# The experts' second matmuls behind the next round's heads, and one PSUM bank for the head loop's layer norm, q, k and v

**Profiler page.** One profiled execution on the slowest core, in us unless ns is written; L12 is line 12 of the kernel. 1 busy time (PEld: TensorE's weight loads), 2 busy tenths in 40 slices (PEclk: granted clock), 3 DMA queues, 4 the chain that ended last, 5 costly groups with the idle time before them and its releaser, 6 DMA issues. The chain is left out here.

```text
span 5890.1 us, 138166 instructions
## 1 busy us (share of the span) xinstructions
PE 4969.5 (84%) x51650; PEld 3767.1 (64%) x51650; DVE 2852.7 (48%) x5184; ACT 2793.9 (47%) x5234; POOL 1605.6 (27%) x3310
## 2 busy tenths in 40 slices
PE   4788888888888888888888888888678998899666
PEld 3566666666666666666666666666468888788555
DVE  2344444444444444444444444444366666666355
ACT  2455555554555555555555555555433333333233
POOL 1233333333333333333333333332321111211000
PEclk6687788787788788878778878877755555555666
DMA  3343343344344334434434433433232222321221
GB/s 60 39 51 62 50 57 64 49 58 63 49 54 67 49 52 56 62 50 55 65 49 52 67 51 52 62 56 44 68 77 60 60 60 60 69 62 28 66 69 60
DMA packets 727163, 336.33 MB, mean 57 GB/s; under 512 B 580572, under 2 KB 665652, under 8 KB 725452
## 3 DMA queue, kind: packets, MB, share of 16 engines
q1 hardware_dynamic: 726860, 331.79, 35.1%
HBM read 197.34 MB, written 134.25 MB: 56 GB/s over the span
## 5 line engine op out<-in xcount | busy, mean ns | idle before, releaser
L1039 DVE TENSOR_TENSOR hs<-gl,P 128x544 f32<-128x544 f32 x512 | 369.4, 721 | 1129.7 <-ACT gl L842 799.0
L1015 DVE TENSOR_REDUCE nmx<-P 91x3 f32<-91x816 f32 x512 | 513.2, 1002 | 629.7 <-PE P L508 517.4
L549 PE MATMUL P<-hs,w_s 128*128 128x272 f32 x2048 | 575.2, 404 | 55.9 <-DVE hs L1039 55.9
L542 PE MATMUL P<-x,w_s 128*128 128x272 f32 x2048 | 581.5, 407 | 15.8 <-ACT gl L842 15.8
L508 PE MATMUL P<-ks,qs 96*91 96x136 bf16 (+1 forms) x3072 | 390.7, 286 | 241.1 <-DMA ks<-qk_d 171.0
L508 PEld LDWEIGHTS P<-ks,qs 96*91 96x91 bf16 (+1 forms) x3072 | 311.5, 168 | 289.3 <-DMA ks<-qk_d 168.8
L523 PE MATMUL P<-qs,ks 99*91 99x136 bf16 (+1 forms) x3072 | 391.7, 286 | 120.4 <-ACT pT L860 120.3
L842 ACT ACTIVATE gl<-P,vec_s 128x272 f32<-128x272 f32 x1024 | 436.4, 487 | 103.6 <-PE P L542 99.3
L860 ACT ACTIVATE pT<-P 91x816 f32<-91x816 f32 x512 | 433.7, 847 | 107.6 <-PE P L523 99.9
L549 PEld LDWEIGHTS P<-hs,w_s 128*128 128x128 f32 x2048 | 391.9, 197 | 143.7 <-DVE hs L1039 69.5
L542 PEld LDWEIGHTS P<-x,w_s 128*128 128x128 f32 x2048 | 366.5, 191 | 171.1 <-issue 61.2
(11 more groups left out here) (202 smaller groups left out, 9491.5 us busy)
## 6 DMA issues: line engine op xcount, KB each, us to landing
kin<-feat_d SPq DMA_DIRECT2D x68, 768.0 KB, 8.9
feat_d<-feat SPq DMA_DIRECT2D x128, 318.5 KB
xb<-in_x SPq DMA_DIRECT2D x64, 429.0 KB, 3.4
qk_d<-parts SPq DMA_DIRECT2D x512, 51.0 KB, 6.9
qs<-qk_d SPq DMA_DIRECT2D x384, 68.0 KB, 2.3
ks<-qk_d SPq DMA_DIRECT2D x384, 68.0 KB, 2.3
feat_d<-feat SPq DMA_DIRECT2D x64, 315.0 KB
rd<-read_d SPq DMA_DIRECT2D x192, 45.5 KB
```

The source lines that it names most:

```text
L542: last = mm(P[:, 2 * (e % 2) + k, 0:L], w1_s[:, e, k * D:(k + 1) * D], x2[:, p, :], start=True, stop=True)
L549: last = mm(P[:, 5, 0:L], w2_s[:, e, k, :], hs[:, e % 2, k, :], start=False, stop=(e == E1 - 1 and k == 1))
L1015: V.tensor_reduce(nmx[:, h % 2, :], P[0:RT, 0:2, 0:3 * HALF].rearrange("p a (t c) -> p t a c", t=3), AX.XY, ALU.max, negate=True).then_inc ...
L1039: V.tensor_tensor(hs[:, e % 2, :, :], gl[:, e % 2, :, :], P[:, 4, 0:L].unsqueeze(1).to_broadcast([128, 2, L]), ALU.mult)\
```

**Old kernel.**

| | before |
|---|---|
| time, median of 3 runs | 5886.72 us (5877.22 to 5890.28) |
| the profiled execution | 5892.25 us, span 5890.1 us |
| TensorE matmuls (PE) busy | 4969.5 us, 84% of the span |
| TensorE weight loads (PEld) busy | 3767.1 us, 64% |
| VectorE (DVE) busy | 2852.7 us, 48% |
| ScalarE (ACT) busy | 2793.9 us, 47% |
| GpSimd (POOL) busy | 1605.6 us, 27% |
| granted TensorE clock, mean of the span | 0.736 of full speed |
| packets of transfers | 727163, 336.33 MB |

**Task.**

```python
h = concat(tokenize(x), txt)                       # (64, 272, 128)
n = layernorm(h)
q, k, v = n @ Wq.T + bq, n @ Wk.T + bk, n @ Wv.T + bv        # 8 heads of 16
ctx = softmax(q @ k.T / 4) @ v
h1 = h + layernorm(ctx @ Wo.T + bo + n) * gamma + beta
x2 = layernorm(h1)
comb = softmax(x2 @ Wr.T + br), kept where it is among the token's two largest
hid[e] = gelu(x2 @ W1[e] + b1[e])                  # 128 -> 256, for all 8 experts
h2 = h1 + sum_e comb[e] * (hid[e] @ W2[e] + b2[e])           # 256 -> 128
```

**Patch.**

`down` leaves the expert loop: the products with the gates are kept for all 8 experts (`hs` grows from 2 to 8 slots), and the next round multiplies one of them behind each head, into bank 7, with the bias matmuls ahead of the first. GpSimd copies h1 into `h2` at the start of that round, and VectorE adds the sum behind the head loop; h2 is stored one round later. The gates' broadcast alternates between banks 4 and 5. To free bank 7, the two halves of the head loop's layer norm go one after the other through bank 6, as do q, k and v. The rest of the change is the semaphores and helper signatures that go with this.

```diff
         gl = sb("gl", [128, 2, 2, L])
-        hs = sb("hs", [128, 2, 2, L])
+        hs = sb("hs", [128, E1, 2, L])
...
             def tokens(b):
                 pe.wait_ge(x_in, (b + 1) * 16)
                 if known(b, 1):
-                    pe.wait_ge(k_out, b)
+                    pe.wait_ge(h0_ready, b)
...
-                elif k == 2 and which:
-                    if there(i + 1):
-                        pe.wait_ge(h0_ready, i + 2)
-                        pe.wait_ge(text_ready, i + 2)
-                        last = mean(1, h0[:, 1 - p, :])
+                elif k == 1 and there(i + 1):
+                    pe.wait_ge(h0_ready, i + 2)
+                    pe.wait_ge(text_ready, i + 2)
                     if there(i - 1):
                         pe.wait_ge(y1_ready, i)
-                        last = mean(0, y1[:, :])
-                    last.then_inc(ln_a.mean_mm, 1)
+                    mean(6, h0[:, 1 - p, :]).then_inc(token_mean_mm, 1)
+                elif k == 3 and there(i - 1):
+                    pe.wait_ge(y1_ready, i)
+                    if there(i + 1):
+                        pe.wait_ge(token_centred, i + 2)
+                    mean(6, y1[:, :]).then_inc(ln_a.mean_mm, 1)
...
-                elif k == 9 and which:
-                    spread(ln_a, i + 1, which)
+                elif k == 8 and there(i + 1):
+                    pe.wait_ge(ln_a.diag_ready, i + 2)
+                    spread(1, 6).then_inc(token_bc_mm, 1)
+                elif k == 9 and there(i - 1):
+                    pe.wait_ge(ln_a.diag_ready, i + 2)
+                    if there(i + 1):
+                        pe.wait_ge(xn1_ready, i + 2)
+                    spread(0, 6).then_inc(ln_a.bc_mm, 1)
                 elif k == 11 and there(i + 1):
-                    pe.wait_ge(ln_a.ready, i + 2)
+                    pe.wait_ge(xn1_ready, i + 2)
+                    if there(i - 1):
+                        pe.wait_ge(ln_a.ready, i)
                     mm(P[:, 6, 0:L], wqkv_s[:, 0, :], xn1[:, 1 - p, :], start=True, stop=True).then_inc(q_mm, 1)
-                    mm(P[:, 7, 0:L], wqkv_s[:, 1, :], xn1[:, 1 - p, :], start=True, stop=True).then_inc(k_mm, 1)
+                elif k == 12 and there(i + 1):
...
                 elif k == 13 and there(i + 1):
-                    pe.wait_ge(q_out, i + 2)
+                    pe.wait_ge(k_out, i + 2)
                     mm(P[:, 6, 0:L], wqkv_s[:, 2, :], xn1[:, 1 - p, :], start=True, stop=True).then_inc(v_mm, 1)
...
                 elif k == 5 and which:
-                    spread(ln_b, i - 1, which)
+                    pe.wait_ge(ln_b.diag_ready, i)
+                    for half in which:
+                        last = spread(half, 6 + half)
+                    last.then_inc(ln_b.bc_mm, 1)
...
             def down(b, e):
                 pe.wait_ge(hs_ready, b * E1 + e + 1)
                 for k in range(2):
-                    last = mm(P[:, 5, 0:L], w2_s[:, e, k, :], hs[:, e % 2, k, :],
+                    last = mm(P[:, 7, 0:L], w2_s[:, e, k, :], hs[:, e, k, :],
                               start=False, stop=(e == E1 - 1 and k == 1))
                 last.then_inc(down_mm, 1)
+
+            def biases(i, p):
+
+                if there(i + 1):
+                    pe.wait_ge(h0_ready, i + 2)
+                elif known(i, 5):
+                    pe.wait_ge(proj_out, (i - 3) * 3)
+                for c in range(PARTS):
+                    mm(P[:, 7, 0:L], b2_h[:, c, :], combT[:, 1 - p, :], start=c == 0, stop=False)
...
                         pe.wait_ge(v_in, (i + 1) * 16)
                         if known(i, 3):
-                            pe.wait_ge(h2_ready, i - 2)
+                            pe.wait_ge(hs_ready, (i - 2) * E1)
...
@@ -591,25 +616,27 @@
                             maxima(i, h + 1)
                         if heads:
                             shifted(i, h, p)
+                        if downs:
+                            if h == 0:
+                                biases(i, p)
+                            down(i - 3, h)
                         first(2 * h + 1, i, p)
                     if experts:
                         up(i - 2, 0, p)
                         pe.wait_ge(combT_ready, i - 1)
-                        if not heads:
-                            pe.wait_ge(h2_ready, i - 2)
-                        for c in range(PARTS):
-                            mm(P[:, 5, 0:L], b2_h[:, c, :], combT[:, p, :], start=c == 0, stop=False)
...
                         if experts:
                             if e + 1 < E1:
                                 up(i - 2, e + 1, p)
-                            if e:
-                                down(i - 2, e - 1)
                             if e == 0 and heads:
                                 pe.wait_ge(ctx_out, (i + 1) * 2)
-                            mm(P[:, 4, 0:L], erow_h[:, e, :], combT[:, p, :], start=True, stop=True).then_inc(bc_mm, 1)
+                            if e >= 2:
+                                pe.wait_ge(hs_ready, (i - 2) * E1 + e - 1)
+                            elif not heads:
+                                pe.wait_ge(hs_ready, (i - 2) * E1)
+                            mm(P[:, 4 + e % 2, 0:L], erow_h[:, e, :], combT[:, p, :], start=True, stop=True).then_inc(bc_mm, 1)
...
                     if there(i + 2):
                         tokens(i + 2)
-                    if experts:
-                        down(i - 2, E1 - 1)
...
+            def base(i, p):
+
+                pool.wait_ge(h1_ready, i - 2)
+                if known(i, 4):
+                    pool.wait_ge(ln_b.centred, i - 1)
+                    pool.wait_ge(h2_stored, (i - 3) * 16)
+                copy(h2[:, :], h1[:, 1 - p, :]).then_inc(h2_base, 1)
...
                 def __call__(self, i, p):
+                    if there(i - 3):
+                        base(i, p)
...
-                elif k == 2 and which:
-                    squares(ln_a, i + 1, which)
+                elif k == 4 and which:
...
+                    A(sq[:, f, :], xc[:, f, :], ACT.Square).then_inc(ln_a.squared, 1)
...
+                elif k == 12 and there(i + 1):
                     act.wait_ge(k_mm, i + 2)
-                    A(qkvT[:, 1, :], P[:, 7, 0:L], ACT.Identity, bias=vec("bk")).then_inc(k_out, 1)
+                    A(qkvT[:, 1, :], P[:, 6, 0:L], ACT.Identity, bias=vec("bk")).then_inc(k_out, 1)
...
-                elif k == 2 and (ends or begins):
...
+                elif k == 1 and begins:
+                    dve.wait_ge(token_mean_mm, i + 2)
+                    dve.wait_ge(h0_ready, i + 2)
+                    dve.wait_ge(text_ready, i + 2)
+                    centre(1, 6, h0[:, 1 - p, :]).then_inc(token_centred, 1)
+                elif k == 3 and ends:
+                    dve.wait_ge(ln_a.mean_mm, i)
+                    dve.wait_ge(y1_ready, i)
+                    centre(0, 6, y1[:, :]).then_inc(ln_a.centred, 1)
+                elif k == 7 and (ends or begins):
...
+                elif k == 8 and begins:
+                    dve.wait_ge(token_bc_mm, i + 2)
+                    scaled(1, 6, xn1[:, 1 - p, :]).then_inc(xn1_ready, 1)
+                elif k == 9 and ends:
+                    dve.wait_ge(ln_a.bc_mm, i)
+                    scaled(0, 6, z1[:, :]).then_inc(ln_a.ready, 1)
+                elif k == 11 and ends:
...
                             first(k, i, p)
+                    if there(i - 3):
+                        dve.wait_ge(down_mm, (i - 2) * E1)
+                        dve.wait_ge(h2_base, i - 2)
+                        V.tensor_tensor(h2[:, :], h2[:, :], P[:, 7, 0:L], ALU.add).then_inc(h2_ready, 1)
                     for e in range(E1):
                         if experts:
                             dve.wait_ge(gelu_done, (i - 2) * 2 * E1 + 2 * e + 2)
                             dve.wait_ge(bc_mm, (i - 2) * E1 + e + 1)
-                            if e >= 2:
-                                dve.wait_ge(down_mm, (i - 2) * E1 + e - 1)
-                            V.tensor_tensor(hs[:, e % 2, :, :], gl[:, e % 2, :, :],
-                                            P[:, 4, 0:L].unsqueeze(1).to_broadcast([128, 2, L]), ALU.mult)\
+                            V.tensor_tensor(hs[:, e, :, :], gl[:, e % 2, :, :],
+                                            P[:, 4 + e % 2, 0:L].unsqueeze(1).to_broadcast([128, 2, L]), ALU.mult)\
...
-                    if experts:
-                        dve.wait_ge(down_mm, (i - 1) * E1)
-                        if known(i, 3):
-                            dve.wait_ge(h2_stored, (i - 2) * 16)
-                        V.tensor_tensor(h2[:, :], h1[:, p, :], P[:, 5, 0:L], ALU.add).then_inc(h2_ready, 1)
```

More of the change, by code:

```diff
@@ L269, in images @@
         ln_a, ln_b = Norm("ln_a"), Norm("ln_b")
+        token_mean_mm = sem("token_mean_mm")
+        token_centred = sem("token_centred")
+        token_bc_mm = sem("token_bc_mm")
+        xn1_ready = sem("xn1_ready")
```

(76 more changed lines are left out.)

**Effect.** New time over old: 1.0104, so slower.

| | before | changed kernel |
|---|---|---|
| time, median | 5888.5 us (5877.2 to 5892.8, 4 runs) | 5948.35 us (5940.6 to 5955.2, 4 runs) |
| ratio to before | | 1.0104 (95% interval 1.0085 to 1.0123) |
| the profiled execution | 5892.25 us, span 5890.1 us | 5949.69 us, span 5947.9 us |
| TensorE matmuls busy | 4969.5 us | 5033.2 us |
| GpSimd busy | 1605.6 us | 1632.5 us |

What follows compares the result with a forecast made beforehand. Transfers bound the expert leg, TensorE's work the head leg; 8.1 - 1.7 - 3.1 = +3.3 us a round, about +200 us over some 60 rounds, gave 6080 us, range 5860 to 6250 us.

Steps and rivals of the forecast that it cites:

- the expert leg takes 28.1 us whatever TensorE does in it: From v's evacuation through store and reload to the first scores: a chain of transfers sets 28.1 us, independent of TensorE's work.
- only lengthen the wait for the reload: In the expert leg, the 8 us set free by moving eight second matmuls out would just become longer waiting for the reload.
- +3.3 us a round: Head leg, first scores to next v: 8.1 us added, less 1.7 and 3.1 us; about +200 us over some 60 rounds.
- the term of the moved matmuls: Seven second matmuls ahead of v, 1.08 us each at full clock, add 7.6 us; bias matmuls bring 0.5 us more.
- waits that go or are filled: TensorE's waits for the sum h2, 0.6 us, and exponentials, 1.6 us, plus perhaps 1.5 us of smaller gaps, are saved.
- the clock may be granted 0.85: Head leg at 0.85 instead of 0.67 gives back 6.6 us a round, about 5700 us; faster by over 0.2% given 0.20.
- The split layer norm and the q, k, v order cost little: In the head loop, splitting layer norm and ordering q, k, v adds little, since v keeps its place; no size given.

**Why the prediction was wrong.**

**The main cause of the measured slowdown was not in the sum.** The prediction put no price on the new copy of h1. The change lets GpSimd copy h1 into h2 as its first work of a round, and that copy waits for the landing of the last round's store of h2. GpSimd stood there for 4.2 us a round on average, the first row maxima's parts came late, and TensorE waited for them 2.2 us each time (119.0 us in 54 waits; before, 10.9 us for these parts and 43.4 us for the copy of v, in whose place the new wait stands). With the copy moved behind the second head the kernel took 5897.19 us, ratio 1.0023 (0.9999 to 1.0048). With the copy left where it is and two slots for h2, so that it need not wait for that store, it took 5891.63 us, ratio 0.9992 (0.9976 to 1.0009). The changed kernel has 1.0104 (1.0085 to 1.0123); without the wait the kernel is back at the time of before, or at most 0.5% above it by the wider of the two intervals. The Trainium skill, "DMA: Bandwidth & Descriptors", section "Anatomy of one DMA — SWDGE (gpsimd) path", says, for transfers that GpSimd issues, that the update of the semaphore cannot fire before the last byte is confirmed landed. The trace shows the same for this store, which SyncE issues: in one round it was issued at 2127.68 us, landed 4.95 us later, and GpSimd's copy started at 2132.69 us, within 0.1 us of that. The landing took a median of 5.3 us; before the change, when the same 136 KB were not issued right behind the features' stores, it took 1.8 us. The sum h2 of that round had been ready since 2099.32 us, 28 us before its store was issued; issuing it earlier was not tried.

**The prediction split a round into a head leg, from the first scores of an image to the v of the next, and an expert leg, from there to the next first scores, and said that the expert leg takes 28.1 us whatever TensorE does in it. That was right** for this change: 28.1 us before, 28.1 us after, averaged over 56 rounds. It is no rule. With all eight second matmuls bunched behind the last head that leg took 37.4 us, 18.5 of them at half clock, and TensorE no longer waited for the reload. With the second matmuls left in it and only the split layer norm and the order of q, k and v changed, it took 29.1 us, 6.1 of them at half clock. Nor did the eight matmuls that left it "only lengthen the wait for the reload": TensorE was busy for 24.2 us in it instead of 25.3, since 12.2 us of it fell to half clock.

**"+3.3 us a round" in the head leg was the step that failed**, and within it the term of the moved matmuls. The forecast was 7.0 us more work (seven matmuls at the full clock, 7.6 us, and 0.5 us of bias matmuls, less 1.1 us for the one that goes from the round's tail) less 3.7 us of waits that go or are filled. It left the rest of the leg at its old clock of 0.67. Measured were 2.3 us more busy time (30.8 to 33.1 us) and 1.3 us less idle time (5.0 to 3.7 us), together +1.0 us. Without the wait for the store, with two slots for h2, they were 2.4 us more and 2.2 us less: +0.2 us, 36.0 against 35.8. So the work was 4.7 us too high in the sum and the waits that go 1.5 us too high. The work came out smaller since the time at half clock in that leg fell from 24.4 to 15.7 us. As an estimate, these 8.7 us give back 3.3 to 4.4 us, by a factor between half and full clock of 1.6, as six matmuls of `shifted` show it (0.91 against 0.56 us), or of 2; 7.0 less that is 2.6 to 3.7 us, so the clock is most of the difference and not surely all of it.

**That does not make the moved matmuls free.** The 35.8 us of the kernel before are not the right base for them, because another part of the change gained: the kernel before with only its layer norm, q, k and v taken through one bank had a head leg of 34.5 us. Against that the moved matmuls add 1.5 us in the head leg (with two slots for h2), and the expert leg gives 1.0 us back (29.1 to 28.1 us).

**The rival, "the clock may be granted 0.85", had the direction right and the reason wrong.** It expected more clock from some 6 us more idle time ahead of the first scores. That idle time did not come: the expert leg had 3.9 us of it instead of 2.8, and the wait for the reload grew only from 1.6 to 2.4 us a time (94.2 us in 58 waits, 124.7 in 52). The runs show that the second matmuls between the heads keep the clock up there. In the kernel with the later copy, each of them was replaced by a bf16 matmul of one column: the time at half clock in the head leg rose from 14.6 to 34.6 us, the leg ran at a granted clock of 0.52 in the one round measured alone, and the kernel became 1.7% slower for less work (6012.69 us; 1.0194 against 1.0023). With all of them in one bunch behind the last head it was the same in the head leg (35.8 us at half clock of 37.7), and 6557.15 us in all. What in them does it, their type, their size or the time that they fill, was not tried. Nor is it explained why the kernel before, with none of them between its heads but a dense expert leg at full clock ahead, had 24.4 us at half clock there and not 35.

**"The split layer norm and the q, k, v order cost little" was right**, and a little more: with nothing but this part of the change the kernel took 5866.33 us, ratio 0.9965 (0.9948 to 0.9982). It adds 0.8 us a round for the copy of q, and the wait for the exponentials goes, 109.6 us before and 0.7 us with it. Against this kernel, and not against the one before, moving the matmuls with the wait for the store removed costs 0.3 to 0.6% (0.9992 and 1.0023 against 0.9965).

**The range** of 5860 to 6250 us held the 5948.35 us, and slower was right; but that was luck. The size was three times too large, and the slowdown came from a wait that the sum did not have; with that wait removed the kernel stayed within 0.5% of its old time.

**What to carry to other kernels.**

A matmul moved from one stretch to another does not take its old duration with it: look at the granted clock of both stretches, and ask what the matmuls between the small ones do for it. Here the float32 matmuls spread between small bf16 ones cost 0.3 to 0.6% against leaving them where they were, and in one bunch 11% more.

When a sum is turned into "copy first, add later", read what the copy has to wait for. A buffer with one slot whose store is the last in its queue puts the landing of that store at the head of the next round; a second slot cost 1 KB a partition and gave back the 1%. Look, too, at what that store is issued behind.

Of a change in two or three parts, price every new instruction that stands first in an engine's round, however short; the 0.64 us copy was passed over, and its wait of some 4 us a round was the result.

**What the runs showed of the hardware.**

- A TensorE that is busy by the profile can still be granted half clock. With the second matmuls between the heads (and the later copy of h1) it was busy for 33.91 of 36.60 us of a head leg, 93%, and was granted 0.77; with each of them replaced by a matmul of one column it was busy for 36.44 of 39.20 us, 93% too, and was granted 0.52, with no wait longer than 0.8 us between the heads. The Trainium skill, "TensorE: Matmul & The Clock Gate", Part 1, says that the ratio is set by how busy the array has been recently. The busy time of these traces does not tell the two kernels apart; the kind of matmul does, 1.1 us of float32 with 128 rows and columns behind each head. Busy time in a profile is modelled and is itself longer at half clock, so this speaks of the profile's busy time and not of what the chip counts.
- The clock records show two levels only, 0.5 and 1.0, in all kernels run here.
- With the matmuls in a bunch nearly every round took the same time (period 75.1 us; the head leg 37.4 to 37.8 us and the expert leg 37.4 to 37.5 us in 54 and 55 of 56 rounds), while in the kernel before the head leg varied from 33.3 to 37.7 us from round to round. Why is open.
- One store of 136 KB took a median of 1.8 us from issue to landing in the kernel before, and 5.3 us in the changed kernel, where it is issued right behind the features' stores.
- The same six matmuls of `shifted` take 0.56 us at 1.0 and 0.91 us at 0.5, a factor of 1.6 and not 2; a second matmul takes 1.13 and 2.18 us.
